# Mixture of experts at the end of a two-layer kernel: empty tiles gathered at the end, and an earlier read-back of the accumulators in eight pieces

**Trace summary.** How to read it: one execution, slowest core, us unless ns; L and a number is a source line. 1 busy time by engine, 2 the same in 40 slices (tenths; PEclk the granted TensorE clock), 3 DMA queues, 4 the chain that set the end, 5 groups by cost and what they waited for, 6 DMA issues and landing times. The chain is left out here.

```text
span 1842.9 us, 35610 instructions
## 1 busy us (share of the span) xinstructions
PE 1606.8 (87%) x11911; PEld 998.5 (54%) x11911; DVE 1192.0 (65%) x2678; ACT 1036.1 (56%) x2563; POOL 611.1 (33%) x481
## 2 busy tenths in 40 slices
PE   4788999999999979989997777784599999999993
PEld 3655656656656545555554454553466666666661
DVE  4866797787787779688796777757633333333332
ACT  3447746746747627566574777743655555455451
POOL 4614304304304300000000222212167777777662
PEclk9789999999999989999998998776599999999996
DMA  8820120220120249787786001104356656556536
GB/s 271 285 84 9 55 75 9 62 68 10 65 65 10 69 157 333 239 280 241 227 260 227 12 2 37 36 29 114 78 108 140 150 136 140 137 129 136 131 74 225
DMA packets 143332, 226.57 MB, mean 123 GB/s; under 512 B 37857, under 2 KB 93409, under 8 KB 143032
## 3 DMA queue, kind: packets, MB, share of 16 engines
q1 hardware_dynamic: 107160, 195.90, 33.6%
q0 software_dynamic: 29344, 21.29, 7.1%
q10 hardware_dynamic: 6656, 7.11, 1.1%
HBM read 175.00 MB, written 98.80 MB: 149 GB/s over the span
## 5 line engine op out<-in xcount | busy, mean ns | idle before, releaser
L2751 PE MATMUL g_ps<-ring,xT 128*128 x1572 | 300.8, 327 | 1.1 <-issue 1.1
L1051 POOL TENSOR_TENSOR pr<-pr,sm 128x1444 f32<-128x1444 f32 (+1 forms) x64 | 137.3, 2145 | 385.9 <-DVE sm L1087 385.9
L2700 POOL DMA_INDIRECT acc<-rows,slot_sources x131 | 207.8, 1586 | 107.2 <-issue 78.7
L2857 DVE SCALAR_TENSOR_TENSOR hf<-sg,g_ps 128x192 f32<-128x192 f32 x131 | 46.4, 354 | 238.5 <-ACT sg L2806 206.3
L2751 PEld LDWEIGHTS g_ps<-ring,xT 128*128 128x128 f16 x1572 | 142.8, 98 | 71.9 <-issue 5.5
L2690 POOL DMA_INDIRECT xg<-xtab,slot_sources x131 | 138.0, 1054 | 81.3 <-issue 79.5
L2773 PE MATMUL d_ps<-ring,hT 128*128 x655 | 162.8, 379 | 1.6 <-ACT hT L2819 1.1
L1081 DVE TENSOR_REDUCE sm<-s_banks 128x2 f32<-128x722 f32 (+2 forms) x128 | 97.5, 762 | 67.3 <-PE s_banks L819 64.8
L973 ACT ACTIVATE pr<-s_banks,sm 128x361 f32<-128x361 f32 (+1 forms) x208 | 115.3, 563 | 30.7 <-DVE sm L1081 29.2
L876 PE MATMUL o_bank<-cT,N_hi 128*128 128x400 f16 x512 | 129.7, 335 | 0.0
L819 PE MATMUL s_banks<-kvp,qp 128*128 128x361 f16 (+1 forms) x624 | 116.9, 318 | 10.8 <-ACT pr L973 6.1
(11 more groups left out here) (322 smaller groups left out, 3848.1 us busy)
## 6 DMA issues: line engine op xcount, KB each, us to landing
split_f<-in_gu SPq DMA_DIRECT2D x64, 384.0 KB, 4.5
split_gu<-split_o SPq DMA_DIRECT2D x64, 384.0 KB, 3.1
ring<-split_gu SPq DMA_DIRECT2D x32, 768.0 KB
head<-in_head SPq DMA_DIRECT2D x16, 864.0 KB
tern_w<-in_tern SPq DMA_DIRECT2D x48, 256.0 KB
split_f<-in_down SPq DMA_DIRECT2D x32, 384.0 KB, 4.2
split_d<-split_o SPq DMA_DIRECT2D x32, 384.0 KB, 3.8
ring<-split_d SPq DMA_DIRECT2D x32, 256.0 KB
```

The source lines that it names most:

```text
L1051: nc.gpsimd.tensor_tensor(pr[:, s % 3, 0:n], pr[:, s % 3, 0:n], small[:, s % 3, 2, 0:n].unsqueeze(2).to_broadcast([P, n, KEYS]), ALU.mult) ...
L2700: nc.gpsimd.indirect_dma_start(out=core.acc[i % NACC][:, :], out_offset=bass.IndirectOffsetOnAxis(ap=core.sources[:, i:i + 1], axis=0), in ...
L2751: last = nc.tensor.matmul(g_ps[i % 2][:, 0:2 * INTER], xT[:, i % 2, a * KT + k, :], ring(i, (2 * k + w) * 2 * INTER, 2 * INTER), start=((k ...
```

**Starting point.**

| what | before |
|---|---|
| median of three runs | 1845.92 us |
| profiled execution, span of its trace | 1842.9 us |
| TensorE busy, share of the span | 1606.8 us, 87% |
| VectorE, ScalarE, GpSimd busy | 65%, 56%, 33% |
| TensorE busy from 1600 to 1700 us (experts) | 99.98 of 100 us |
| TensorE busy from 1814 to 1843 us | 0.00 of 29 us |

**Computes.**

```python
probs = softmax(x @ gate_weight.T)              # 1600 tokens x 32 experts
topv, topi = top_k(probs, 8)
combine = zeros((1600, 32)).at[arange(1600)[:, None], topi].add(routing_weights)
def expert_step(acc, xs):
    w_gu, w_d, c_e = xs
    g, u = split(x @ w_gu.T, 2)                 # 192 and 192 columns
    return acc + (silu(g) * u) @ w_d.T * c_e[:, None], None
out, _ = scan(expert_step, zeros_like(x), (gate_up_proj, down_proj, combine.T))
x = x + out
```

**Patch.** Up to ten of the empty tiles (SPARE) are no longer spread over the experts but stand behind the last one. They still pass through every engine. A table of six counts, one for each slot of the scatter ring, says how often each slot has been scattered once the last tile ahead of these has been added. SyncE loads the counts into registers and waits for them, in place of the counts of all 131 tiles. Then it issues the read-backs of both accumulators by turns, in eight pieces each in place of four; sums and stores are in eight pieces as well.

```diff
+SPARE = 10
...
-                ts(room[:, :], base_end[:, 2 * NEXP - 1:2 * NEXP], -1.0 / NEXP, TILES / NEXP, ALU.mult, ALU.add)
+                ts(room[:, :], base_end[:, 2 * NEXP - 1:2 * NEXP], -1.0 / NEXP, (TILES - SPARE) / NEXP, ALU.mult, ALU.add)
+                ts(room[:, :], room[:, :], 0.0, None, ALU.max)
...
+                        ts(puts[:, :], tile_of[0:1, 0:NO], spread[0:1, 1, 1, NEXP - 1:NEXP], -1.0 / NO, ALU.subtract, ALU.mult)
+                        ts(puts[:, :], puts[:, :], (NO - 1) / (2.0 * NO), ROUND, ALU.add, ALU.add)
+                        ts(core.put_tab[:, :], puts[:, :], ROUND, 16.0, ALU.subtract, ALU.mult)
...
-    PARTS = 4
+    PARTS = 8
...
-                for n in range(1, NACC + 1):
-                    a = (TILES - 1 + n) % NACC
-                    for s in range(a, NO, NACC):
-                        sp.wait_ge(put[s].sem, put[s].after(len(range(s, TILES, NO)) - 1))
-                    for k in range(PARTS):
+                rows_in = [sp.value_load(core.put_tab[0:1, n:n + 1], min_val=16, max_val=16 * (TILES // NO + 1))
+                           for n in range(NO)]
+                for n in range(NO):
+                    sp.wait_ge(put[n].sem, rows_in[n])
+                for k in range(PARTS):
+                    for a in range(NACC):
                         sp.dma_start(total[a][:, piece(k)], flat(core.acc[a])[:, piece(k)]
                                      ).then_inc(back[k].sem, 16)
```

More of the change, by code:

```diff
@@ L2389, in route @@
     core.end_tab = core.sb(core.whole, "end_tab", [1, NEXP], mybir.dt.int32)
+    core.put_tab = core.sb(core.whole, "put_tab", [1, NO], mybir.dt.int32)
     core.ident_h = core.sb(core.whole, "ident_h", [P, P], F16)
@@ L2398, in route @@
         tiles = core.sb(ctx, "tile_rows", [1, 3, TABLE], F32)
+        puts = core.sb(ctx, "put_counts", [1, NO], F32)
         sel = core.sb(ctx, "slot_sel", [SEQ, BATCH, NEXP], F32)
@@ L2617 @@
 TILES_STEP = 4 + 3
-AFTER_STEP = TILES_STEP + 8
+AFTER_STEP = TILES_STEP + 9
 PLACE_STEP = AFTER_STEP + 9
```

**Outcome.** The kernel now needs 0.88% less time.

The changed kernel took 1827.56 us, the median of four runs (1824.59 to 1829.05), against 1846.04 us for the kernel before: a ratio of 0.9912 (not quite the quotient of the medians, which is 0.990), with a 95% interval of 0.9891 to 0.9933. The span of its profiled execution is 1826.8 us, against 1842.9 us.

A forecast was written before the change was run, and what follows sets the result against it. The prediction took the kernel's tail to be bound by transfers. Hiding the read-backs was to save about 19 us, routing to give back about 0.5 us, from 1846.04 us: 1827 us, between 1822 and 1833.

The forecast's parts named there:

- bound by transfers: Kernel's tail, 1814 to 1843 us: TensorE does nothing while DMA is busy 0.88 of the time at 339 GB/s.
- 12,800 rows fill some 116 tiles: Expert tiles: half a tile lost by each of 32 experts, so some 15 of 131 empty, all ten end places used.
- the reads start about 36 us earlier: Accumulator read-backs: the wait that starts them ends about 36 us earlier, from seven tiles' weighing taking 25.4 us.
- they take about 20 us and lie wholly beside the empty tiles: The two read-backs: about 20 us together, now wholly beside empty tiles, which move no rows.
- VectorE's own order then sets the end: Final sums wait for VectorE, not data: eight halves take about 7.7 us, to 1818.8, then 4 to 6 us more.
- routing gives back about 0.5 us: Routing: the few small operations added there cost about 0.5 us of the saving.
- the end would be at 1823 to 1825 us: End of the span: sums done at 1818.8 us, then 4 to 6 us to the end.
- TensorE's end would stay near 1813 us: End of TensorE's work: stays near 1813 us, as the number of tiles and the work on each stay.
- VectorE's last tile work at 1811.1: VectorE's last tile work, just ahead of the sums: ends at 1811.1 us, from 1810.72 + 0.36.
- the 19 us less 0.5 of the sum: Whole kernel: a saving of about 19 us, less about 0.5 us for operations added to routing.
- the way to the other side: Experts and queues: closer full tiles and delayed scatters and gathers stall TensorE some 23 us, time 1850 us; slower: chance 0.02.

**Why the prediction was right, and which steps were off.**

The main cause is as forecast: the two read-backs, 6.55 MB, now run beside ten tiles that move no rows, while TensorE is busy anyway. With the wait for all 131 tiles put back and all else of the change kept, the kernel took 1848.93 us in place of 1827.56, 1.0026 times the kernel before (0.9996 to 1.0057). With no empty tile held for the end it took 1849.71 us, 1.0015 times (0.9995 to 1.0036). So the early wait, over tiles held for the end, is the whole gain; the other parts of the change bring none that the times show. Point by point:

- That the tail, counted here from the end of VectorE's last tile work to the end of the span, was bound by transfers: right, and more plainly than the forecast said. From the first read to the end it takes 27.9 us in the kernel before and 27.9 us with the wait for all tiles put back, whatever the number of pieces; in the latter DMA is at 0.99 for 26 us and moves 9.83 MB, two reads of 3.28 MB and stores of 3.28 MB.
- That 12,800 rows fill some 116 tiles, so that some 15 are empty and all ten places are used: the places are used, as ten scatters follow the one that releases the reads, but the count is wrong by a factor of five. The reference keeps an expert of a token only where its scaled weight is at least 0.05; 5003 rows move, in 55 tiles, and 76 are empty. This did no harm, as only ten are held for the end and either count is above ten.
- That the reads start about 36 us earlier: the last wait ahead of a read ended at 1823.35 us before and ends at 1786.51 us now, 36.8 us. The first read left at 1814.96 before, so it is 28.5 us earlier: the kernel before didn't wait for both accumulators.
- That they take about 20 us and lie wholly beside the empty tiles: right. They run from 1786.51 to 1807.3 us, 20.8 us. DMA is at 0.94 from 1786 to 1802 us, TensorE is busy for 16.00 of these 16.00 us, and the first sum starts 7.5 us after the last read has landed.
- That VectorE's own order then sets the end: right but for the last half microsecond. Its last tile work ends at 1814.87 us, the eight sums follow without a gap and take 7.30 us (forecast 7.7), and the end comes 4.7 us after the last sum (forecast 4 to 6). In all 11.9 us, where the kernel before took 31.8. What the forecast didn't have is GpSimd: SyncE is done with the last store at 1826.03 us, but GpSimd's closing DRAIN, behind the scatters of the last empty tiles, ends at 1826.56.
- That routing gives back about 0.5 us: it took 0.62 us more.
- That the end would be at 1823 to 1825 us of the profiled span: off, it is 1826.8. The step that failed is that TensorE's end would stay near 1813 us (it came at 1817.2), and with it VectorE's last tile work at 1811.1; that came 3.8 us later. Of this 4.32 us stand in the trace ahead of all that the change touches, 0.62 us are routing, and 1.15 us came back among the experts. The last attention output ahead of the change starts between 1219.0 and 1224.0 us over the six traces, with the same code up to there, so a difference of that size between two profiled runs can't be laid to the change. Over the medians the saving was 18.5 us, near the 19 us less 0.5 of the sum.
- That stalls among the experts or behind delayed scatters would eat the gain, the way to the other side: GpSimd did wait for landings, 9.9 us in five waits after 1780 us, but these stayed off TensorE's path: its expert work took 484.6 us, against 485.8 us in the kernel before. With all empty tiles spread again it took 484.5 us, and with ten at the end and the wait for all 485.9 us.

Two shapes of the gain were tried. With five empty tiles kept, the time was 1833.93 us and the tail 18.9 us: the reads started at 1802.81 us and the end was still set by the bytes, 29.2 us later. My own expectation of 12 to 14 us for that tail fell, because it had the reads end 6 us after VectorE's last tile work. They took 20.8 us, as in the changed kernel, and ended 10.5 us after it; the stores came through mostly behind them and took another 7.5 us after the last sum. With four pieces in place of eight the time was 1827.46 us: the trace gives the smaller pieces a tail shorter by 1.7 us (11.9 against 13.6), of which some 0.6 us lie on the path of the sums and stores and the rest at GpSimd's closing DRAIN, and the times can't tell that apart.

Nothing was run between five and ten kept tiles. By an estimate from these traces reads, sums and stores take 28 to 29 us from the first read on, so the reads have to start by 1798 to 1799 us to end with the rest at 1826.8. That is 11 to 12 us later than they do, or three tiles at 3.6 us: by this estimate seven kept tiles would do.

**What to carry to other kernels.**

Work of a fixed size that is partly empty is a place to hide a tail in: order it so that the empty part comes last, and let the tail wait for the part that counts. Count the bytes of the whole tail, stores included, to see how early it must start (here 9.83 MB, 28 us); from there on the next engine in line, here VectorE with 11.9 us of sums and a last store, sets the end, with GpSimd's closing half a microsecond behind it, and a still earlier start is worth nothing. Count on the chip how much of the work is empty before you choose what to do with it: by an estimate, 76 empty tiles at 3.6 us hold TensorE for some 270 us here, many times the 18.5 us that hiding the tail beside ten of them saves. No run here leaves an empty tile out. Compare tails from a common event, since two profiled runs of the same code differed by up to 5 us ahead of it.

**What the runs showed of the hardware.**

A scatter without rows still lands late beside other transfers. The last one moved no row in either kernel; it landed 8.29 us after its issue beside the first read-back of the kernel before, and 2.72 us after it with the reads held until then. The Trainium skill, "DMA: Bandwidth & Descriptors", section "Queues, rings and completion order", says that the increment of a semaphore lands only after every earlier write from the same DMA engine, across its queues. The 8.29 and 2.72 us agree with that, though they don't show the mechanism.

Stores issued while reads were still under way, all by SyncE, came through mostly behind them. With the wait for all tiles put back the first store was issued at 1826.59 us and the last read landed at 1837.27; by then 6.96 MB had moved, of which 6.55 are the reads.

Holding the first read until the last scatter has landed doesn't help, in spite of that faster landing: the tail grew from 31.8 to 34.7 us, as the reads began 2.9 us later and every byte still had to pass.

GpSimd's last two scatters took 2.11 and 2.04 us in the changed kernel, where they fell beside VectorE's sums; the ones just before took 1.55 us:

```profile
1812.88 1.55 POOL L2709 DMA_INDIRECT acc<-rows,slot_sources  x1 [2.17 <-ACT rows L2842]
1815.99 2.11 POOL L2709 DMA_INDIRECT acc<-rows,slot_sources  x1 [1.56 <-DMA acc<-rows,slot_sources]
1818.77 2.04 POOL L2709 DMA_INDIRECT acc<-rows,slot_sources  x1 [0.67 <-issue]
```

The Trainium skill, "GPSIMD Engine Reference", section "1. Specifications", says that GpSimd shares its SBUF interfaces with VectorE and that instructions of VectorE with two SBUF inputs contend with it. The sums have two such inputs, but the traces agree only in part. With five kept tiles a scatter took 1.55 us although a sum ran beside it:

```profile
1819.48 1.55 POOL L2709 DMA_INDIRECT acc<-rows,slot_sources  x1 [2.26 <-DMA acc<-rows,slot_sources]
1819.54 0.99 DVE L2883 TENSOR_TENSOR accT<-accT,end_rows 128x800 f32<-128x800 f32 x1 [1.17 <-DMA end_rows<-acc]
```

What made the two scatters longer stays open. Nor is it shown that they cost nothing, as they stand ahead of GpSimd's closing DRAIN, which is the last to end in the changed kernel. That ended 5.8 us after the last scatter's row in the changed kernel (1820.81 and 1826.56) and 8.3 us after it with five kept tiles (1821.03 and 1829.33); what it waits for isn't shown.
